# Band mask of two groups of transposed scores: a VectorE minimum on the exponentials in place of identity products on TensorE

### What does this kernel compute?

```python
x = _layernorm(x + windowed_attention(x))            # attention 1: 16 heads of 16, window 128, prefix 16
x = _layernorm(x + causal_cross_attention(x, ctx))   # attention 2: one head of 256
x = _layernorm(x + nested_attention(x))              # attention 3: 8 heads, nested widths

# attention 1, the mask that the change acts on
diff = q_pos[:, :, None] - kt_pos[:, None, :]
mt = (diff >= 0) & (diff < W) & (kt_pos[:, None, :] >= P)      # W = 128, P = 16
scores = jnp.concatenate([jnp.where(mg, sg, neg), jnp.where(mt, st, neg)], axis=-1)
out = softmax(scores) @ vcat
```

### What does the change do?

For the groups in `BAND_AFTER`, the second and the fourth, the identity product is left out, and the scores matmuls end their accumulation by themselves. A new constant `keepT` holds 3e38 where the mask lets through and 0 where it doesn't. VectorE takes the minimum of it and the exponentials of the two banks, four blocks of 128 queries in one instruction in place, and the value products of these groups wait for it. The call for group 1 stands between `divide3` and `norm_XN`, the one for group 3 between the add L855 and norm 3.

```diff
+BAND_AFTER = (1, 3)
...
+            def keep_band(t, g):
+
+                a = t - LAG["A"]
+                if not on("A", t):
+                    return
+                if g not in BAND_AFTER:
+                    return
+                dve.wait_ge(exp1, N_T1 * a + 3 * g + 2)
+                p = PT1[:, g, 0:2, :].rearrange("p f (u w q) -> p (f u) w q", u=2, w=2)[:, :, 1, :]
+                nc.vector.tensor_tensor(p, p, cst("keepT").unsqueeze(1).broadcast_to([P, 4, P]), ALU.min)\
+                    .then_inc(band1, 1)
...
+                keep_band(t, 0)
                 if on("C", t):
                     divide3(c)
+                keep_band(t, 1)
                 if on("C1", t) and not draining(t):
                     norm_XN(c1)
+                keep_band(t, 2)
                 if on("C", t):
                     dve.wait_ge(attn3, c + 1)
...
                                                 Y3[r0:r1, tile, f0:f1], ALU.add).then_inc(ln3, 1)
+                keep_band(t, 3)
+                if on("C", t):
                     dve.wait_ge(ln3, N_LN3 * c + 4)
                     norm(3, Y3, ln3, N_LN3 * c, 4)
...
-                        mm(bank[:, u * S:u * S + S], k1[:, h, 0:P], q1[:, h, :], start=(u == 0), stop=False,
+                        last = mm(bank[:, u * S:u * S + S], k1[:, h, 0:P], q1[:, h, :], start=(u == 0 or g in BAND_AFTER),
+                           stop=(g in BAND_AFTER),
                            skip_group_check=True)
-                    last = mm(bank.rearrange("p (u w q) -> p u w q", u=2, w=2)[:, :, 1, :], identb[:],
-                              masks["mask_k0"][:].rearrange("p (u q) -> p u q", u=2), start=False, stop=True,
-                              skip_group_check=True)
+                    if g not in BAND_AFTER:
+                        last = mm(bank.rearrange("p (u w q) -> p u w q", u=2, w=2)[:, :, 1, :], identb[:],
+                                  masks["mask_k0"][:].rearrange("p (u q) -> p u q", u=2), start=False, stop=True,
+                                  skip_group_check=True)
...
                 pe.wait_ge(select1, N_SEL1 * a + 2 * g + 1)
+                if g in BAND_AFTER:
+                    pe.wait_ge(band1, len(BAND_AFTER) * a + BAND_AFTER.index(g) + 1)
...
+    put("keepT", np.where(band.T == 0.0, 3.0e38, 0.0))
```

More of the change, by code:

```diff
@@ L70 @@
 _at = 0
-for _name, _n in (("ident", 128), ("band", 128), ("causal", 128), ("bandT", 128),
+for _name, _n in (("ident", 128), ("band", 128), ("causal", 128), ("bandT", 128), ("keepT", 128),
                   ("pick1", H1), ("pick3", H3)):
@@ L197, in build @@
         qk3_ready, exp3 = sem("qk3_ready"), sem("exp3")
-        low1, y3_ready, select1, x1b_ready = (
-            sem(n) for n in ("low1", "y3_ready", "select1", "x1b_ready"))
+        low1, y3_ready, select1, x1b_ready, band1 = (
+            sem(n) for n in ("low1", "y3_ready", "select1", "x1b_ready", "band1"))
         rstd_ready = {i: sem(f"rstd_ready{i}") for i in (0, 1, 3)}
```

### What did one profiled run look like?

How to read it: one execution, slowest core, us unless ns; L and a number is a source line. 1 busy time by engine, 2 the same in 40 slices (tenths; PEclk the granted TensorE clock), 3 DMA queues, 4 the chain that set the end, 5 groups by cost and what they waited for, 6 DMA issues and landing times.

```text
span 683.6 us, 17921 instructions
## 1 busy us (share of the span) xinstructions
PE 647.6 (95%) x6141; PEld 462.9 (68%) x6141; DVE 500.3 (73%) x1820; ACT 348.1 (51%) x788; POOL 275.4 (40%) x492
## 2 busy tenths in 40 slices
PE   7899899999999999999999999999999999979785
PEld 5446577777767777677776777677777677757553
DVE  4647587888778787878868787777878787866462
ACT  2134636565554647455563656456464746526431
POOL 3132635444334535434343534334453543424311
PEclk9789999999999999999999999999999999999998
DMA  8851616153341616134151605225161524300000
GB/s 261 229 165 38 195 40 186 40 168 81 93 142 46 184 54 185 39 111 135 50 174 46 192 31 169 78 66 169 49 177 55 154 72 134 100 16 3 16 16 16
DMA packets 46893, 71.38 MB, mean 104 GB/s; under 512 B 3760, under 2 KB 39280, under 8 KB 43760
## 3 DMA queue, kind: packets, MB, share of 16 engines
q1 hardware_dynamic: 46832, 70.67, 35.0%
HBM read 41.30 MB, written 29.36 MB: 103 GB/s over the span
## 4 chain that ended last, share of the span: by engine, by line
PE 76%; DVE 11%; issue 5%; ACT 3%; DMA 2%; POOL 2%; SPq 0%; DVEq 0%; ACTq 0%; POOLq 0%
PE acc L875 8%; PE misc L881 7%; PE misc L875 7%; PE col_ps L1107 4%; PE acc L1135 4%; PE acc L1082 4%; PE row_ps L942 4%; PE misc L1159 3%; PE row_ps L875 2%; PE col_ps L1055 2%; PE row_ps L964 2%; PE misc L889 2%; PE row_ps L1115 2%; PE misc L1013 2%; PE acc L1140 2%
## 5 line engine op out<-in xcount | busy, mean ns | idle before, releaser
L437 POOL TENSOR_TENSOR rstd<-vare,minus_half 128x2 f32<-128x2 f32 (+1 forms) x48 | 38.7, 807 | 187.8 <-DVE nmean L647 147.8
L430 POOL TENSOR_TENSOR parts<-rest,parts 128x512 bf16<-128x512 f32 x32 | 38.0, 1192 | 154.2 <-ACT parts L494 154.2
L720 DVE CUSTOM_DVE_ANT_0 unused<-row_ps,CST 128x256 f32<-128x256 f32 x256 | 92.8, 420 | 8.1 <-issue 7.8
L588 ACT ACTIVATE PT<-col_ps 128x512 f32<-128x512 f32 x128 | 69.8, 601 | 24.6 <-PE col_ps L1109 24.6
L422 POOL TENSOR_SCALAR_AFFINE_SELECT PT<-PT 128x512 f32<-128x512 f32 x128 | 82.0, 641 | 0.0
L875 PE MATMUL acc<-XT,W 128*128 128x256 f32 x256 | 73.2, 395 | 0.1
L753 DVE RECIPROCAL rsum<-acc 128x128 f32<-128x128 f32 (+1 forms) x64 | 36.8, 615 | 31.3 <-PE acc L1082 31.2
L710 DVE TENSOR_REDUCE nmax<-row_ps 128x4 f32<-128x512 f32 x64 | 43.4, 680 | 20.7 <-PE row_ps L937 20.2
L942 PE MATMUL row_ps<-K,Q 96*128 96x256 bf16 x256 | 51.0, 282 | 1.5 <-DVE nmax L720 0.9
L875 PEld LDWEIGHTS acc<-XT,W 128*128 128x128 f32 x256 | 43.4, 191 | 13.3 <-issue 8.6
L588 ACT ACTIVATE PT<-row_ps 128x512 f32<-128x512 f32 x64 | 38.1, 595 | 23.7 <-PE row_ps L1115 23.7
(11 more groups left out here) (167 smaller groups left out, 1721.3 us busy)
## 6 DMA issues: line engine op xcount, KB each, us to landing
stacks_dram<-parts SPq DMA_DIRECT2D x32, 384.0 KB, 4.0
Q<-stacks_dram SPq DMA_DIRECT2D x16, 768.0 KB, 5.7
K<-stacks_dram SPq DMA_DIRECT2D x16, 768.0 KB, 5.6
stacks_dram<-parts SPq DMA_DIRECT2D x32, 256.0 KB, 3.8
XT<-in_xT SPq DMA_DIRECT2D x16, 256.0 KB, 5.6
stacks_dram<-parts SPq DMA_DIRECT2D x32, 128.0 KB, 4.1
XR<-in_x SPq DMA_DIRECT2D x16, 256.0 KB, 2.8
CT<-in_ctxT SPq DMA_DIRECT2D x16, 256.0 KB, 5.5
```

The costliest lines, as they stand in the source:

```text
L430: nc.gpsimd.tensor_tensor(parts[:, i, 2, :, :].rearrange("p m t -> p (m t)"), rest[:, i, :], parts[:, i, 1, :, :].rearrange("p m t -> p (m ...
L437: nc.gpsimd.tensor_tensor(rstd[:, i:i + norms, :], vare[:, i:i + norms, :], minus_half[:, 0:2 * norms].rearrange("p (n q) -> p n q", q=2), ...
L588: nc.scalar.activation(PT1[:, j // 3, j % 3, :], BANKS[COL_BANKS1[j % 3]], ACT.Exp, scale=0.25).then_inc(exp1, 1)
L720: last = nc.vector.tensor_tensor_reduce(unused[:, h, :], row_ps[:, (j + 1) % 2, u * S:u * S + S], mask_last[:], -1.0, 3.0e38, ALU.add, ALU ...
```

### How fast was the old version?

| what | value |
|---|---|
| median of three runs | 685.12 us |
| the profiled execution: its time, its span | 685.32 us, 683.6 us |
| TensorE (PE) busy | 647.6 us, 95% |
| VectorE (DVE) busy | 500.3 us, 73% |
| ScalarE (ACT) busy | 348.1 us, 51% |
| GpSimd (POOL) busy | 275.4 us, 40% |
| chain that ended last | PE 76%, DVE 11%, issue 5%, ACT 3% |
| mean granted TensorE clock | 0.984 |

### What did the forecast say?

TensorE, busy for 95% of the span, was taken to bound the kernel. 14 x 0.85 = +11.9 us, less 0.9 us in the two first steps, took 685.1 to 696 us, and unseen slack to 695; range 687 to 701 us.

### What happened to the run time?

New time over old: 1.0156, so slower.

| | before | after |
|---|---|---|
| median of 4 runs | 685.79 us | 696.35 us (693.85 to 697.95) |
| ratio, 95% interval | | 1.0156 (1.0112 to 1.0199) |
| span of the profiled execution | 683.6 us | 694.8 us |
| TensorE busy | 647.6 us | 646.0 us |
| VectorE busy | 500.3 us | 514.4 us |

The kernel became 10.6 us slower. These are, of the page of the changed kernel, the head, the first busy times and the first line of the chain.

A forecast was written before the change was run, and what follows sets the result against it.

The forecast's parts named there:

- The cause it named: Stage C: the first minimum, 0.6 us ahead of the scaling of XN, makes the output products begin 0.5 us later.
- The saving on TensorE: Ahead of stage C's output products: four mask products dropped per sequence, 4 x 0.11 = 0.44 us, become a wait.
- four output products: Stage C: the output products, the first at L1168, that all the dropped mask products precede; counted as four.
- The second minimum: VectorE after the add: another 0.6 us; last transpose later by 0.55 + 0.6 us, attention 1's projection by 0.85 us.
- The first steps: The two first steps without stage C: the mask products are saved there, -0.9 us.
- 14 x 0.85 = 11.9 us: The 14 steps running stages A and C together: each loses 0.85 us at the projection, +11.9 us in all.
- slack that could not be seen: Between steps: some unseen slack takes a little of the loss, so 695 us is said in place of 696.

### Why was the prediction right, and where its terms were off?

The forecast was 695 us; 696.35 us was measured, 10.6 us more than before the change. The cause it named is the cause. Its sum came close in part by luck, as several of its terms were off and the errors made up for each other.

Times of a step are told here from the first reciprocal of stage C in it, VectorE's first instruction there.

**The main cause.** The new minimum of the second group stands on VectorE ahead of the scaling of XN, and the output products of stage C may only start when that scaling has read their bank. The prediction had them start 0.5 us later for it. They start at 4.79 us in place of 4.34, and what follows on TensorE is delayed with them. With that one instruction moved behind the scaling, and nothing else changed, the kernel took 688.8 us in place of 696.35. With only the second group changed it took 692.4 us and had the same steady step of 38.93 us as with both (the shorter of two kinds of step that alternate); with only the fourth changed it took 686.8 us, with a step of 38.33 us against 38.39 before the change. In the traces, from the reciprocal to the last projection of attention 1, the changed kernel lost 8.8 us over the 14 steps in which attention 1 and stage C run together, and the second group alone 8.2 us. By the medians the second group alone makes 7.7 of the 10.6 us (692.4 against 684.7 of the kernel before beside it); the other 3 are followed only in part below.

**The saving on TensorE.** The prediction held that the removed products, 0.11 us each, would turn into a wait at that place. So it was: with all of them put back and the minima kept, the kernel took 695.5 us. Its detail was wrong. It had TensorE arrive 0.44 us earlier; half of it was lost before that, since the wait with the products put back was only 0.23 us shorter. The products that turn Z, behind the scores of the second group, now wait 0.17 us for ScalarE's Z and start 0.85 us behind the reciprocal as before (306.83 - 305.98, and 310.87 - 310.02):

```profile
310.87 0.65 PE L909 MATMUL misc<-CST,Z 128*128 128x128 f32 x4 [0.17 <-ACT Z L504]
```

Even with products and minima both left out, the output products started at 4.18 us, 0.16 us earlier than before, and the kernel took 683.2 us, 1.8 us less than the kernel before beside it: an engine that was busy for 95% of the span had other engines a tenth or two of a microsecond behind it, at two places in each step. The prediction also speaks of four output products; the trace has six per sequence (two on each of L1168 to L1170), which changes nothing in its sum.

**The second minimum.** Here a term was mis-sized. The prediction put the 0.6 us of this minimum on a chain that ends in the last projection of attention 1: the last transpose later by 0.55 + 0.6 us, and the projection, after what was spare between the two, by 0.85 us. Measured were 0.67 us for the transpose (12.09 to 12.76) and 0.55 for the projection (12.44 to 12.99). The projection does not wait for that transpose, with the second minimum or without it: with the second group alone changed the transpose ends at 12.63 us, and the projection starts at 12.98 all the same. The chain that ended last in the changed kernel has instructions of TensorE alone from the output products to the projection (start, length, engine, tile, line):

```profile
314.81 0.70 PE misc L1192 x2
...
321.87 0.87 PE misc L1183 x4
322.73 0.21 PE row_ps L954
322.95 0.23 PE row_ps L957 x4
323.17 0.92 PE misc L1183 x4
```

So the whole 0.55 us is the first minimum's: 0.45 at the start of the output products, and 0.10 because the first two of them, behind a wait, take 0.70 us in place of 0.60. And VectorE's own path, from the add of their result to the last transpose, grew by 0.12 us rather than 0.6, because another instruction on it became faster. The small scaling of the variances (groups by form over the whole span: busy us, mean ns) was this before and after:

```profile
L646 DVE TENSOR_SCALAR vare<-mv 128x2 f32<-128x2 f32 x32 | 12.0, 375 | 0.6
```

```profile
L649 DVE TENSOR_SCALAR vare<-mv 128x2 f32<-128x2 f32 x32 | 5.2, 164 | 0.6
```

Before, 14 of the 32 took 0.65 us and all others 0.16 to 0.17. The 14 are those of norm 3 in the steps with attention 1, and each began within 0.01 us of a selection on GpSimd:

```profile
313.55 0.64 POOL L422 TENSOR_SCALAR_AFFINE_SELECT PT<-PT 128x512 f32<-128x512 f32 x1
313.55 0.65 DVE L646 TENSOR_SCALAR vare<-mv 128x2 f32<-128x2 f32 x1
```

Now it starts when that selection is all but over, and takes 0.17 us. The minimum pays for most of itself with a collision that it avoids by chance. With the fourth group alone changed the mean was 164 ns as well, and with the second alone 373, which ties it to the second minimum.

**The first steps.** The prediction credited 0.9 us to the two steps without stage C. From the first scores of attention 1 of the first sequence to those of the third (39.06 to 108.79 us before, 38.88 to 109.72 in the changed kernel) they became 1.1 us longer instead. The credit was too large in itself: with products and minima both left out, the two steps became only 0.3 us shorter. The loss of the changed kernel arose between 75.1 and 84.3 us, where its trace has a stretch of 3.4 us at the lower clock (0.51, near the 1.2 GHz level); before, the clock there was full. Windows of the changed kernel and of the one before (length; busy us of PE, PEld, DVE, ACT, POOL; granted clock; DMA share, GB/s):

```profile
75.10:78.50 3.40, 3.40 (x28) 2.19 (x28) 0.50 (x2) 1.41 (x4) 3.40 (x9) 0.51 1.06 367
```

```profile
74.90:78.50 3.60, 3.27 (x47) 1.98 (x48) 1.15 (x4) 2.77 (x6) 3.60 (x11) 1.00 1.00 343
```

Whether the change has to do with it stays open. With the second group alone changed the two steps became 1.0 us longer as well, at full clock, with a wait of 1.4 us for a DMA in them. And the traces differ by more than that ahead of everything the change touches: the seven of them reach the first scores at 36.2 to 39.5 us.

So the sum came out near with errors against each other. Forecast were 14 x 0.85 = 11.9 us in the steps with stage C, -0.9 in the first ones, and 1 us off for slack that could not be seen; measured in the trace were 8.8, +0.9 ahead of the first step with stage C, and 1.5 us more between the steps. Of these, 1.0 us lies in one step near the end, where the lower clock lasted 6.8 us (617.9 to 624.7) in place of 3.4 (610.3 to 613.7). Whether the change makes such stretches more frequent is not settled: the mean clock differs between runs of one and the same kernel (0.981 to 0.989 before the change), and each kernel has only one trace. The mean clocks of the runs point that way: 0.981 or less in 2 of 25 runs of the kernel before, in 5 of 10 with the fourth group alone changed, in 3 of 10 with the first minimum moved, and in none of 10 with products and minima left out. That the fourth group alone costs 0.3% while its steady step is 0.06 us shorter is likewise not settled step by step; its trace has a lower clock for 10.2 us near the end.

### What carries over to other kernels?

Before work is moved to an engine that is idle for a quarter of the time, look at the spot in its program where the work would stand and at the first instruction behind it whose end another engine waits for: here 0.60 us of VectorE's time ahead of such an instruction cost 8 us over 14 steps, and behind it, in a wait that was there anyway, 0.5 us over the same stretches, though the whole kernel still took 3.9 us more than before. A removed instruction is worth what the next wait on its engine leaves of it, and a chain that shows no wait may have its waits only 0.15 us away. Measure slack from a common event in the step, and ask what else is delayed by it before adding delays up.

### What did the runs show of the hardware?

**VectorE and GpSimd hold each other up.** In one step the minimum starts 0.09 us behind a selection on GpSimd and takes 1.09 us where 0.67 to 0.73 is usual; GpSimd's fence, one value per partition, next takes 0.63 us where 0.19 is usual, until the minimum is over. Timeline of the changed kernel:

```profile
631.19 0.64 POOL L425 TENSOR_SCALAR_AFFINE_SELECT PT<-PT 128x512 f32<-128x512 f32 x1
631.28 1.09 DVE L792 TENSOR_TENSOR PT<-PT,CST 128x512 f32<-128x512 f32 x1
631.79 0.63 POOL L420 TENSOR_TENSOR pool_fence<-minus_half 128x1 f32<-128x1 f32 x1
```

This delayed the end of the scaling of XN in that step from 4.73 to 5.15 us behind the first reciprocal and made the longest of the 14 waits for it, 1.4 us. Over the span the fence's mean went from 195 to 235 ns (before, then after; 298 ns with the first minimum moved behind the scaling):

```profile
L417 POOL TENSOR_TENSOR pool_fence<-minus_half 128x1 f32<-128x1 f32 x128 | 25.0, 195 | 51.0 <-ACT PT L588 50.4
...
L420 POOL TENSOR_TENSOR pool_fence<-minus_half 128x1 f32<-128x1 f32 x128 | 30.0, 235 | 54.3 <-ACT PT L591 54.2
```

The Trainium skill ("SBUF — State Buffer", the section on SBUF's two separate sides) states that a VectorE instruction with two SBUF inputs and a GpSimd instruction that reads SBUF take a shared port pair as an exclusive lock, so that the second blocks rather than shares. Both inputs of the minimum are in SBUF, and the trace agrees in that the one that starts second is lengthened each time: the minimum by 0.41 us with 0.55 us of the selection still to run, the fence by 0.44 with 0.58 of the minimum still to run.

**The granted clock goes with a part of the scatter.** Of 25 runs of the kernel before on one chip, the 11 with a mean clock of 0.987 or more took 683.9 us on average, 7 with 0.984 took 685.4, and 2 with 0.981 took 689.4. It is not all of it: at one and the same 0.989 single runs took 681.9 and 686.6 us. In each of the traces of the seven kernels the lower clock follows a wait near the end: after TensorE stood idle for 2.3 to 2.4 us for ScalarE's exponential of attention 2, it lasted 3.4, 6.8 or 10.2 us. The Trainium skill ("TensorE: Matmul & The Clock Gate", the section on HAM oscillation) tells of a kernel in which TensorE's waits bring its clock to half for the work behind them. The traces agree at that place. Elsewhere a wait alone does not decide it: at 75 us TensorE stood idle about equally long in the changed kernel and in the one before (rows in this order), and the clock behind it was 0.51 in the one and 1.00 in the other.

```profile
75.07 1.06 PE L1159 MATMUL acc<-PT,V 128*32 128x256 f32 x8 [1.11 <-POOL PT L425]
```

```profile
75.22 0.64 PE L1135 MATMUL acc<-PT,V 128*32 128x256 f32 x8 [1.08 <-POOL PT L422]
```

The same eight products took 1.06 us at the lower clock and 0.64 at the full one. Differences below half a per cent between single runs of this kernel are therefore not to be read without several runs of each side and the clock beside them.
